# First layer of a two-layer graph network: column sums on TensorE, three-part operand by VectorE and two casts, first four row blocks aggregated chunk by chunk

## What was changed

The column sums of layer one come from 32 fp32 matmuls of a matrix of ones with the rows of H (in eight groups of four), added up in one PSUM bank. VectorE does the scaling of a chunk, both the subtraction of the high part and the low part itself (a subtraction that writes bf16), so that ScalarE has two casts for each chunk. The three parts of a row lie one behind the other, 129 values each, and not interleaved one by one. ScalarE makes the mask of quarter (1, 0), a one-column exponential and the weights before it keeps quarter (0, 2). The masks and the kept quarters of pair 1 and the mask of quarter (2, 0) are put between the chunks. TensorE aggregates blocks 0 and 1 with every chunk as it comes, takes in block 2 at chunk 4 and block 3 at chunk 5 (each catches up with the chunks before), and then goes on with pair 2.

```diff
@@ -106,7 +106,7 @@
         PRODS = 4
         arena_b = sb("arena_b", [P, NB * W0 * 2], u8)
         v0 = part(arena_b, 0, [NB, W0], bf16)
-        v0_parts = v0[:, :, 0:3 * C0].rearrange("p j (c s) -> p j c s", s=3)
+        v0_parts = v0[:, :, 0:3 * C0].rearrange("p j (s c) -> p j s c", s=3)
         xin = part(arena_b, 0, [NB, D], f32)
         raw0 = part(arena_b, 18432, [NB, 6], f32)
         att_row = part(arena_b, 19200, [2 * D], f32)
@@ -179,6 +179,7 @@
         ps_p2 = [ps_p, ps[:, 5 * BANK:5 * BANK + 2 * E1].rearrange("p (k c) -> p k c", k=2)]
         hT2 = [hT[:, :, :], cent[:, :, :]]
         ps_si = [ps[0:HEADS * GB, g * 2 * BANK:g * 2 * BANK + P] for g in range(2)]
+        ps_colsum = ps[:, 6 * BANK + P:6 * BANK + P + D]
         ps_acc = ps[:, :].rearrange("p (b c) -> p b c", c=BANK)
 
 
...
@@ -497,26 +496,11 @@
 
             nc.gpsimd.memset(colsum[:, :], 0.0).then_inc(colsum_steps, 1)
             pool.wait_ge(colsum_steps, 1)
-            for t in range(NT):
-                pool.wait_ge(h0_made, t + 1)
-                for k in range(2):
-                    add_to_colsum(2 * t + k, 2 * t + k + 2)
-
-            pool.wait_ge(one_made, 2)
-            pool.wait_ge(wj_made, 1)
-            for c in range(NCH):
-                js = slice(c * CH, (c + 1) * CH)
-                nc.gpsimd.tensor_tensor(hx[:, js, 0:C0], hx[:, js, 0:C0],
-                                        wj[:, js].unsqueeze(2).to_broadcast([P, CH, C0]), ALU.mult)\
-                    .then_inc(v0_scaled, 1)
-            pool.wait_ge(hsum_done, 1)
-            nc.gpsimd.memset(colsum[:, :], 0.0).then_inc(colsum_steps, 1)
-            pool.wait_ge(colsum_steps, NB + 2)
 
             def sums(s):
                 wait_value(pool, h1_made, s * 2 + 2)
                 for k in range(2):
-                    add_to_colsum(s * 2 + k, s * 2 + (k + NB + 3))
+                    add_to_colsum(s * 2 + k, s * 2 + (k + 2))
 
             with pool.Fori(0, NT) as s:
                 sums(s)
@@ -587,21 +571,36 @@
                     keep(0, 0)
                 if t == 12:
                     keep(0, 1)
-            keep(0, 2)
             compare(1)
-            keep(0, 3)
+            nc.scalar.activation(columns[:, 6:7], eps[:, :], ACT.Exp).then_inc(exp_ready, 1)
             act.wait_ge(neg_made, 1)
             nc.scalar.activation(wj[:, :], hx[:, :, D + 1], ACT.Exp, bias=max_neg[:, :]).then_inc(wj_made, 1)
-            act.wait_ge(fac_made, 1)
-            nc.scalar.activation(fac[:, :], fac[:, :], ACT.Exp).then_inc(wj_made, 1)
-
-            for c, s in V0_STEPS:
+            keep(0, 2)
+
+            def cast_high(c):
                 js = slice(c * CH, (c + 1) * CH)
-                if s == 0:
-                    act.wait_ge(v0_scaled, c + 1)
-                else:
-                    act.wait_ge(v0_rest, V0_REST_COUNT[c, s])
-                nc.scalar.activation(v0_parts[:, js, :, s], hx[:, js, 0:C0], ACT.Copy).then_inc(v0_cast, 1)
+                act.wait_ge(v0_scaled, c + 1)
+                nc.scalar.activation(v0_parts[:, js, 0, :], hx[:, js, 0:C0], ACT.Copy).then_inc(v0_high, 1)
+
+            def cast_middle(c):
+                js = slice(c * CH, (c + 1) * CH)
+                act.wait_ge(v0_rest, c + 1)
+                nc.scalar.activation(v0_parts[:, js, 1, :], hx[:, js, 0:C0], ACT.Copy).then_inc(v0_middle, 1)
+
+            for k in range(NCH + 1):
+                if k < NCH:
+                    cast_high(k)
+                if k == 0:
+                    keep(0, 3)
+                if k > 0:
+                    cast_middle(k - 1)
+                if k == 1:
+                    act.wait_ge(fac_made, 1)
+                    nc.scalar.activation(fac[:, :], fac[:, :], ACT.Exp).then_inc(wj_made, 1)
+                if 2 <= k < 6:
+                    keep(1, k - 2)
+                if k == 6:
+                    compare(2)
 
             def body(t, u, has0, has3, ahead=True):
                 v = 1 - u
...
@@ -787,13 +785,39 @@
 
             nc.vector.memset(hx[:, :, D:C0], 1.0).then_inc(one_made, 1)
             nc.vector.memset(v0[:, :, W0 - 1:W0], 1.0).then_inc(one_made, 1)
-            dve.wait_ge(hsum_done, 1)
-            nc.vector.tensor_copy(hsum0[:, :], ps[:, 3 * BANK:3 * BANK + D]).then_inc(hsum_read, 1)
-            for c, s in V0_RESTS:
+            def scale_rows(c):
                 js = slice(c * CH, (c + 1) * CH)
-                dve.wait_ge(v0_cast, V0_COUNT[c, s - 1])
-                nc.vector.tensor_tensor(hx[:, js, 0:C0], hx[:, js, 0:C0], v0_parts[:, js, :, s - 1],
-                                        ALU.subtract).then_inc(v0_rest, 1)
+                dve.wait_ge(colsum_read, c + 1)
+                nc.vector.tensor_tensor(hx[:, js, 0:C0], hx[:, js, 0:C0],
+                                        wj[:, js].unsqueeze(2).to_broadcast([P, CH, C0]), ALU.mult)\
+                    .then_inc(v0_scaled, 1)
+
+            def take_high(c):
+                js = slice(c * CH, (c + 1) * CH)
+                dve.wait_ge(v0_high, c + 1)
+                nc.vector.tensor_tensor(hx[:, js, 0:C0], hx[:, js, 0:C0], v0_parts[:, js, 0, :], ALU.subtract)\
+                    .then_inc(v0_rest, 1)
+
+            def make_low(c):
+                js = slice(c * CH, (c + 1) * CH)
+                dve.wait_ge(v0_middle, c + 1)
+                nc.vector.tensor_tensor(v0_parts[:, js, 2, :], hx[:, js, 0:C0], v0_parts[:, js, 1, :],
+                                        ALU.subtract).then_inc(v0_made, 1)
+
+            dve.wait_ge(one_made, 2)
+            dve.wait_ge(wj_made, 1)
+            for k in range(NCH + 2):
+                if k < NCH:
+                    scale_rows(k)
+                if 1 <= k < NCH + 1:
+                    take_high(k - 1)
+                if k >= 2:
+                    make_low(k - 2)
+                if k == NCH:
+                    dve.wait_ge(colsum_read, NCH)
+                    nc.vector.tensor_copy(hsum0[:, :], ps_colsum).then_inc(hsum_read, 1)
+                if 1 <= k < 4:
+                    compare(1, k)
             dve.wait_ge(wj_made, 2)
 
             def take(t, u, has0, has2, has3, half):
@@ -811,7 +835,7 @@
                 def step_sum():
                     dve.wait_ge(l0_done, t * 2 - 2)
                     nc.vector.tensor_reduce(
-                        agg[:, :, :], ps_l0_pair[u][:, :, 0:3 * C0].rearrange("p k (c s) -> p k c s", s=3),
+                        agg[:, :, :], ps_l0_pair[u][:, :, 0:3 * C0].rearrange("p k (s c) -> p k c s", s=3),
                         AX, ALU.add).then_inc(epi, 1)
                     nc.vector.tensor_scalar(lone[:, two], ps_l0_pair[u][:, :, W0 - 1], 0.0, None, ALU.is_equal)\
                         .then_inc(l0_read, 1)
...
@@ -1228,27 +1247,35 @@
                     turn(0)
             turn(1)
             pe.wait_ge(max_part, 1)
-            nc.tensor.matmul(ps[0:1, 6 * BANK:6 * BANK + P], small[:, 0:1], ident[:, :],
+            nc.tensor.matmul(ps[0:1, 5 * BANK:5 * BANK + P], small[:, 0:1], ident[:, :],
                              start=True, stop=True).then_inc(max_row, 1)
+            def add_columns(c):
+                for B in range(c * CH, (c + 1) * CH):
+                    last = nc.tensor.matmul(ps_colsum, ones[:, :], hx[:, B, 0:D], start=(B == 0), stop=(B == NB - 1))
+                last.then_inc(colsum_read, 1)
+
+            add_columns(0)
             pe.wait_ge(max_one, 1)
             nc.tensor.matmul(ps[:, 7 * BANK:7 * BANK + 1], ones[0:1, :], small[0:1, 2:3],
                              start=True, stop=True).then_inc(max_all, 1)
 
-            pe.wait_ge(colsum_steps, NB + 1)
-            column_sums(3, hsum_done)
-
-            def aggregate(B):
+            for c in range(1, 4):
+                add_columns(c)
+
+            def aggregate(B, chunks=range(NCH)):
 
                 s = B // 2
                 pe.wait_ge(adj_kept, 2 * B + 2)
                 if B % 2 == 0 and s >= 2:
                     pe.wait_ge(l0_read, s - 1)
-                for J in range(NB):
-                    if B == 0 and J % CH == 0:
-                        pe.wait_ge(v0_cast, V0_COUNT[J // CH, 2])
-                    last = nc.tensor.matmul(ps_l0[s % 2][B % 2], adj_f8[:, J // 2, B * P:(B + 1) * P, J % 2],
-                                            v0[:, J, :], start=(J == 0), stop=(J == NB - 1))
-                last.then_inc(l0_done, 1)
+                for c in chunks:
+                    if s < 2:
+                        pe.wait_ge(v0_made, c + 1)
+                    for J in range(c * CH, (c + 1) * CH):
+                        last = nc.tensor.matmul(ps_l0[s % 2][B % 2], adj_f8[:, J // 2, B * P:(B + 1) * P, J % 2],
+                                                v0[:, J, :], start=(J == 0), stop=(J == NB - 1))
+                if NCH - 1 in chunks:
+                    last.then_inc(l0_done, 1)
 
             def project_rows(s):
 
@@ -1264,24 +1291,35 @@
                 pe.wait_ge(adj_kept, 4 * NT)
```

(41 more changed lines are left out.)

## What the kernel has to compute

```python
def L0(X, A, W_fc, b_fc, w_att, b_att):          # X: relu(layernorm(x))
    H = X @ W_fc + b_fc
    s_src = H @ w_att[:d];  s_dst = H @ w_att[d:]
    scores = s_src[:, None] + s_dst[None, :] + b_att
    scores = jnp.where(A > 0, scores, NEG_INF)
    return softmax(scores, axis=1) @ H           # a row without neighbours: the mean of H

h = relu(layernorm(x));  x = x + L0(h, adj, ...)
h = relu(layernorm(x));  x = x + L1(h, adj, ...)  # four heads, e = leaky(si + sj), softmax, layer norm
```

## Where the time went without the edit

| | before |
|---|---|
| time, median of 3 runs | 773.11 us (771.8 to 773.65) |
| profiled execution: its time, its span | 772.12 us, 769.9 us |
| PE / DVE / ACT / POOL busy | 629.0 / 625.2 / 590.4 / 69.6 us |
| L1249 PE matmul, block aggregation of layer one | x1024, 180.5 us |
| L604 ACT cast 128x516 | x24, 21.9 us, mean 1073 ns |
| L795 DVE subtraction 128x516 | x16, 15.6 us, mean 1005 ns |
| L752 DVE mask of a quarter | x48, 58.5 us, mean 1224 ns |
| granted TensorE clock, mean of the span | 0.946 |

### Profiler output for the unedited kernel

How to read it: one execution, slowest core, us unless ns; L and a number is a source line. 1 busy time by engine, 2 the same in 40 slices (tenths; PEclk the granted TensorE clock), 3 DMA queues, 4 the chain that set the end, 5 groups by cost and what they waited for, 6 DMA issues and landing times.

```text
span 769.9 us, 22972 instructions
## 1 busy us (share of the span) xinstructions
PE 629.0 (82%) x9936; PEld 531.3 (69%) x9936; DVE 625.2 (81%) x1092; ACT 590.4 (77%) x518; POOL 69.6 (9%) x103
## 2 busy tenths in 40 slices
PE   0827999999999953879997899988899988989850
PEld 0713666666666633878897798987898877888850
DVE  4856465646465546879999999999999999999998
ACT  0778454554545347999999999999999999989941
POOL 0580000000000010000000000000000000030054
PEclk9966999999999976999999999999999999999985
DMA  6732979898889021001001001010010010010022
GB/s 223 301 111 96 365 303 365 326 361 331 343 344 339 33 71 57 3 2 57 3 3 56 3 12 48 3 57 2 3 57 3 3 57 2 3 57 3 2 70 95
DMA packets 20961, 87.98 MB, mean 114 GB/s; under 512 B 2304, under 2 KB 11392, under 8 KB 11392
## 3 DMA queue, kind: packets, MB, share of 16 engines
q1 hardware_dynamic: 19712, 86.06, 29.4%
q10 hardware_dynamic: 1152, 0.49, 0.2%
HBM read 82.28 MB, written 4.26 MB: 112 GB/s over the span
## 4 chain that ended last, share of the span: by engine, by line
DVE 37%; PE 32%; issue 16%; ACT 12%; DMA 2%; POOL 1%; SPq 0%; DVEq 0%; ACTq 0%; POOLq 0%
PE ps L1249 22%; DVE arena_a L988 11%; ACT arena_a L656 8%; DVE arena_a L980 6%; DVE arena_a L971 4%; PE ps L1311 4%; PE ps L1214 4%; DVE arena_b L1000 4%; PE ps L1194 2%; ACT arena_b L604 2%; DMA arena_b<-in_x_dram 2%; DVE arena_b L364 1%; DVE hx L795 1%; POOL bd L493 1%; DVE hT L1114 1%
## 5 line engine op out<-in xcount | busy, mean ns | idle before, releaser
L1311 PE MATMUL ps<-arena_b,arena_a 128*128 128x99 bf16 x8192 | 391.3, 209 | 65.3 <-DVE arena_a L980 39.8
L1311 PEld LDWEIGHTS ps<-arena_b,arena_a 128*128 128x128 fp8e4 x8192 | 374.0, 98 | 82.7 <-issue 26.7
L656 ACT ACTIVATE arena_a<-arena_a,nsj 128x2048 int8<-128x2048 f32 x216 | 414.6, 1991 | 10.2 <-DVE arena_a L988 8.5
L1249 PE MATMUL ps<-arena_b,adjT 128*128 128x388 bf16 x1024 | 180.5, 333 | 13.4 <-ACT arena_b L604 13.4
L980 DVE TENSOR_TENSOR arena_a<-arena_a,adjT 128x1024 uint32<-128x1024 uint32 x128 | 152.9, 1215 | 13.4 <-ACT arena_a L656 13.3
L1249 PEld LDWEIGHTS ps<-arena_b,adjT 128*128 128x128 fp8e4 x1024 | 99.6, 98 | 84.8 <-ACT arena_b L604 10.6
L988 DVE TENSOR_TENSOR arena_a<-arena_a,adjT 128x1024 uint32<-128x1024 uint32 x128 | 155.4, 1222 | 1.6 <-PE ps L1311 1.6
L557 ACT ACTIVATE adjT<-ps 128x1024 uint16<-128x1024 uint16 x64 | 62.2, 1021 | 95.8 <-PE ps L1214 95.8
L752 DVE TENSOR_SCALAR arena_a<-arena_a 128x2048 fp8e4<-128x2048 int32 x48 | 58.5, 1224 | 14.9 <-DMA arena_a<-in_adj_dram 14.6
L872 DVE RECIPROCAL rstd<-std 128x2 f32<-128x2 f32 x16 | 2.6, 165 | 67.5 <-ACT std L610 67.5
L493 POOL TENSOR_TENSOR bd<-bd,hx 128x128 f32<-128x128 f32 x64 | 31.4, 491 | 240.0 <-ACT hx L627 207.7
(11 more groups left out here) (138 smaller groups left out, 355.5 us busy)
## 6 DMA issues: line engine op xcount, KB each, us to landing
arena_a<-in_adj_dram SPq DMA_DIRECT2D x64, 1024.0 KB, 7.3
arena_a<-si_rows SPq DMA_DIRECT2D x8, 1024.0 KB, 4.6
arena_b<-in_x_dram SPq DMA_DIRECT2D x4, 512.0 KB, 7.7
arena_c<-in_x_dram SPq DMA_DIRECT2D x16, 128.0 KB, 5.4
x_rows<-arena_c SPq DMA_DIRECT2D x16, 128.0 KB, 2.0
arena_a<-x_rows SPq DMA_DIRECT2D x2, 1024.0 KB, 5.0
out_dram<-arena_a SPq DMA_DIRECT2D x8, 256.0 KB, 2.1
arena_b<-in_L_gnn_w_att_dram ACTq DMA_DIRECT2D x1, 128.0 KB, 5.5
```

The source lines that it names most:

```text
L656: last = nc.scalar.activation(near_i8[u % RING][:, :, p], srow[g], ACT.Sign, scale=-1.0, bias=nsj[:, h, jj * 4 + 2 * k + p:jj * 4 + 2 * k ...
L1249: last = nc.tensor.matmul(ps_l0[s % 2][B % 2], adj_f8[:, J // 2, B * P:(B + 1) * P, J % 2], v0[:, J, :], start=(J == 0), stop=(J == NB - 1))
L1311: ins = nc.tensor.matmul(ps_acc[:, bank, at:at + W1], (far_f8[k] if b else near_f8[(2 * jj + k) % RING])[:, n * P:(n + 1) * P, p], v1[:, 2 ...
```

## Measured

New time over old: 0.9917, so faster.

The change makes the kernel faster: 766.15 us (765.16 to 767.96) against 772.85 us (771.8 to 773.65), ratio 0.9917 with a 95% interval of 0.9894 to 0.994. That is 6.4 us by the ratio, where 11.3 were forecast. The profiled execution has a span of 763.4 us, 6.5 us less than before.

The account below looks back on a forecast made before the run. The prediction took ScalarE to bound the stage until 70 us, then TensorE; block 4 starting near 81 instead of 92.2 us gave 11 us lasting to the end: 773.1 - 11.3 = 761.8 us, 8 times in 10 between 756.5 and 767.5.

Parts of the forecast that it names:

- Where the limits lay: Before the change, where it acts: ScalarE bounds until 70 us, casts without a gap to 69.92; then TensorE, 5.29 us a block.
- The early start: Scaling no longer waits for GpSimd's column sums: starts at 42.4 instead of 47.2 us; TensorE gets chunk 0 at about 47.5.
- TensorE's work in the stage: From chunk 0: four blocks 21.2, two turns 1.8, sixteen column sums about 4, together 27 us; half clock adds some 2.5.
- block 3 then ends near 77: End of the merged stage on TensorE: block 3 ends near 77 us instead of 91.3.
- the operand's end near 67 us: VectorE's 24 operations of about 0.70 us, three masks of 1.22 and semaphore gaps end near 67 us, ScalarE close beside.
- The stall behind the stage: After block 3, two turns in a row and pair 2's masks stall about 2 us: block 4 starts near 81, not 92.2.
- The way to the slower side: Clock at half throughout the merged stage: 27 us become 54, block 4 starts near 104, kernel 785 us; slower given 0.04.

## Looking back

### Why the prediction was right in direction and too large

**Main cause.** The kernel is 6.4 us faster because the first layer's operand is made sooner and faster: its scaling no longer waits for all of GpSimd's sums, VectorE does three of the five steps of a chunk, and the three parts lie in runs. That part of the change alone takes the kernel from 771.6 to 759.15 us (ratio 0.984, 12.3 us). The merged aggregation of the first four blocks, as the change orders it, gives half of that back: TensorE's turns of blocks 2 and 3 are queued behind aggregation, ScalarE's kept quarters wait for them (6.8 and 8.4 us), the casts of the next chunks wait behind the kept quarters, and TensorE then waits for those chunks (2.6 us twice). With the two turns moved earlier and nothing else altered the kernel takes 758.48 us (ratio 0.9831, against 0.9917 as changed). Against the operand's part alone that is 0.7 us better, which the intervals do not separate.

**Where the limits lay.** The prediction said that ScalarE's casts bound the kernel before the change to 70 us, without a gap, and TensorE after that. Both hold, the first nearly: before, ScalarE was busy for 20.96 of the 21.66 us from 48.26 to 69.92. The 0.7 us it lost are in the part until 56.66, where the chain of waits goes through VectorE's subtractions: they came 1.45 us apart there, while GpSimd scaled. After the change every block behind the fourth keeps its 5.29 us and the gain of 6.6 us at block 4 is still there at the last block (262.83 against 269.44).

**The early start.** Scaling was forecast for 42.4 us and the first chunk at TensorE for 47.5; they came at 41.71 and 46.91. What made it possible is that scaling no longer waits for GpSimd to be through with all sums; that TensorE does the sums matters little. With the operand's part alone, but GpSimd's sums kept and VectorE scaling each chunk as its sum is added, scaling started at 40.94 and the kernel took 760.09 us, ratio 0.9844 against 0.984.

**TensorE's work in the stage.** Forecast were 27 us of work from the first chunk to the end of block 3, and 2.5 us more for half clock. The profile has 128 matmuls at 5.29 us for 32, two turns at 0.89 and four groups of column sums at 0.89: 21.2 + 1.8 + 3.6 = 26.5 us. Half clock cost 3.6 us (2.33, 1.87 and 1.77 us for eight matmuls that take 1.32; 1.69 and 1.71 for sums that take 0.89).

**The step that failed** is "block 3 then ends near 77", the sum of 47.5, 27 and 2.5: it took TensorE for busy throughout and put its waits for the operand at nothing. TensorE was idle for 2.63 + 2.62 us, and after the first gap eight matmuls took 1.87 us instead of 1.32 again. 46.9 + 26.5 + 3.6 + 5.3 gives 82.3; the profile shows 82.43. I had looked at each engine's load in the stage, and put the operand's end near 67 us with ScalarE close beside VectorE; I had not followed one queue's order through the other. The operand was in fact ready at 74.6, later than before the change (69.9). With the two turns moved it was ready at 63.2, TensorE ran without a stop from 47.24 to 74.65 and block 4 started at 77.82. The loads had even been put too high: VectorE's operations were priced at their busy time of 0.70 us, and they come 0.61 us apart.

**The stall behind the stage.** The prediction gave about 2 us to two turns in a row and to masks of pair 2 that wait for VectorE's sums, and went from 77 to 81. Its sum comes out only with the two turns' own 1.8 us beside the 2 us. From 82.43 to 85.60 there are 3.17 us, of which 1.78 are the two turns, so 1.4 us were waits. The earlier start (0.6 us) and this shorter stall (about 0.8 us) hid a part of what the idle times cost.

**The way to the slower side** was a clock at half through the whole stage. It did not happen: from 69.06 to 82.43 the granted clock was 1.00 and 80 matmuls took 13.37 us. The Trainium skill ("TensorE: Matmul & The Clock Gate", section "Why this matters for your kernels") warns of idle gaps between bursts of matmuls, of somewhat longer ones than here. This case agrees in part: the clock fell after the first gap of 2.63 us (0.73 from 56.64 to 62.90), not after the second of 2.62 us (1.00 from 69.06 on).

**Parts in runs** were worth more than the prediction gave them (it named no term for them). With the operand's part alone but its parts interleaved the kernel took 763.32 us (ratio 0.988 against 0.984). A cast took 1.07 us instead of 0.64 and VectorE's low part 1.03 instead of 0.69; it is VectorE that paces a chunk (2.07 us instead of 1.82). Block 4 started 4.7 us later, 1.5 of them from this pace; the other 3.2 came with a lower clock behind it.

**What merging is worth.** With merging alone, the turns early and the operand made as before, the kernel took 769.0 us, ratio 0.9965. Merging puts kept quarters and masks into the very queues that make the operand. On top of the faster operand it brings nothing that the intervals separate (758.48 against 759.15 us): with the turns early block 3 ends 1.6 us sooner than without merging (74.65 against 76.29), but then two turns in a row and waits take 3.17 us where one turn took 0.90, and block 4 starts 0.6 us later (77.82 against 77.19).

### What to carry to other kernels

When work of a later stage is put between the steps of an earlier one, follow each queue in order and ask what stands in front of every step, and on which queue its releaser stands behind what. The load of each engine can fit and the order still cost the gain. Then try the parts of a change apart: here the simpler half alone gave what both together give at their best.

### What the runs showed of the hardware

- TensorE's granted clock stayed at 1.00 through 7 us in which TensorE was busy for only 3.94, after 7 us without a pause. This is the run with the operand's part alone, first 40 to 47 us (column sums), then 47 to 54 us:

```profile
40.00:47.00 7.00, 7.00 (x62) 6.82 (x61) 5.99 (x14) 6.18 (x13) 0.00 (x0) 1.00 0.47 168
47.00:54.00 7.00, 3.94 (x21) 1.43 (x18) 7.00 (x12) 4.68 (x9) 0.00 (x0) 1.00 0.00 0
```

  With the parts interleaved TensorE was busy throughout from 40 to 47 us too. From 47 us on its pauses were 1.24 us long for each chunk and not 0.98, and the clock held to 54 us and then fell:

```profile
47.00:54.00 7.00, 3.09 (x17) 1.25 (x16) 7.00 (x12) 6.62 (x9) 0.00 (x0) 1.00 0.01 2
54.00:60.00 6.00, 3.53 (x13) 1.17 (x12) 5.96 (x9) 4.93 (x5) 0.00 (x0) 0.68 0.00 0
```

  Before the change TensorE was busy for 0.67 us between 40 and 47 us; the clock fell between 45 and 46 us and was back at 1.00 only from 73 us on. With the turns early it fell (0.50 from 48 to 50 us) after an idle time of only 1.29 us, with another of 0.98 us shortly before. The length of the last pause alone did not decide it.
- While GpSimd added up rows, VectorE's operations with two inputs in SBUF came every 0.87 us, alone every 0.61 us, and GpSimd's spacing went from 0.63 to 0.87 us. The Trainium skill ("SBUF — State Buffer", section "SBUF: two separate sides") says that such operations of the two share one pair of ports and exclude each other; the trace agrees in that both slow down together to one common spacing.
- Writing bf16 at a distance of three elements instead of one made a cast of 128x516 go from 637 to 1072 ns and a VectorE subtraction of the same size from 695 to 1032 ns. The subtraction that only reads the interleaved parts did not slow down: it came every 0.60 us either way.
